# Quantised feed-forward passes divided among VectorE, ScalarE and GpSimd, and the input fetched in the stage before its use

### Which function is being tuned?

```python
def fp4_quant_dequant(x):                      # blocks of 16 along the last dim
    xb = x.reshape(shape[:-1] + (shape[-1] // BLOCK, BLOCK))
    scale = jnp.maximum(jnp.max(jnp.abs(xb), axis=-1, keepdims=True) / 6.0, 1e-12)
    xn = xb / scale
    idx = jnp.searchsorted(_MID, jnp.abs(xn))  # grid 0, .5, 1, 1.5, 2, 3, 4, 6
    return (_GRID[idx] * jnp.sign(xn) * scale).reshape(shape)
...
    gate = fp4_linear(x, w_gate)               # both operands quantised; 128 -> 352
    y = fp4_linear(x, w_up)
    h = jax.nn.silu(gate) * y
    return fp4_linear(h, w_down)               # 352 -> 128
...
    x = x + 0.5 * _L0_ffn_ref(_layernorm(x), w_gate, w_up, w_down)
    x = x + _L0_attn_ref(_layernorm(x), ...)
    x = x + 0.5 * _L0_ffn_ref(_layernorm(x), w_gate, w_up, w_down)
```

### What does the change do?

Each feed-forward stage now has three hidden batches (three, three and two tiles). For the second half of x and the first two hidden batches VectorE makes the scales, the scaled values, the exponent masks and the rounding; ScalarE makes the magic number of the rounding as a Relu, and GpSimd the last multiplication by the scale. The first half of x and the last hidden batch stay on VectorE alone. GpSimd also normalises four of the eight rows of tiles. The first batch's x is fetched in the weight stage; a final feed-forward stage writes its result into a tile `y`, stores that, and fetches the other batch's x into `x_sb` behind the store, in both turns of the loop.

```diff
-    HIDDEN = ((0, 5), (5, NT))
+    HIDDEN = ((0, 3), (3, 6), (6, NT))
...
+def quantise_front(link, v, src, amax, scale, rscale, xs, magic):
...
+    link(v.tensor_reduce(amax, by_block(src), AX_X, ALU.max, apply_absolute_value=True))
+    link(v.tensor_scalar(scale, amax, 1.0 / 6.0, 1e-12, ALU.mult, ALU.max))
+    link(v.reciprocal(rscale, scale))
+    link(v.scalar_tensor_tensor(out=by_block(xs), in0=by_block(src), scalar=1.0 - 2.0 ** -24,
+                                in1=rscale.unsqueeze(2).to_broadcast([P, n, QBLOCK]), op0=ALU.mult, op1=ALU.mult))
+    return (lambda: v.tensor_scalar(magic.bitcast(U32), xs.bitcast(U32), 0x7F800000, None, ALU.bitwise_and),
+            lambda: v.tensor_scalar(xs.bitcast(U32), xs.bitcast(U32), 1, None, ALU.bitwise_or))
...
                     if final:
                         sp.wait_ge(x_updated, len(HIDDEN))
-                        sp.dma_start(out[b].rearrange("(t p) d -> p t d", p=P), x_sb[:, :, :]).then_inc(stored, 16)
+                        sp.dma_start(out[b].rearrange("(t p) d -> p t d", p=P), y[:, :, :]).then_inc(stored, 16)
+                        sp.dma_start(x_sb[:, :, :], x[1 - b].rearrange("(t p) d -> p t d", p=P)).then_inc(loaded, 16)
                         sp.wait_ge(stored, 16)
+                        sp.wait_ge(loaded, 16)
...
+                    def back(j):
...
+                        dve.wait_ge(magic_ready, j + 1)
+                        steps.link(v.scalar_tensor_tensor(out=x, in0=m, scalar=ROUND, in1=x, op0=ALU.add, op1=ALU.add))
+                        v.scalar_tensor_tensor(out=x, in0=x, scalar=ROUND, in1=m, op0=ALU.subtract,
+                                               op1=ALU.subtract).then_inc(rounded, 1)
...
+                    whole(xn[:, 0:HB * D], xq[:, 0:HB * D], 0).then_inc(xq_ready, 1)
+                    dve.wait_ge(pool_rows, 1)
+                    front(0)
+                    back(0)
+                    for t in range(3):
+                        hidden(t)
+                    dve.wait_ge(hid_done, 3)
+                    dve.wait_ge(xq_ready, 1)
+                    front(1)
+                    hidden(3)
+                    back(1)
+                    hidden(4)
+                    hidden(5)
+                    dve.wait_ge(hid_done, 6)
+                    dve.wait_ge(x_scaled, 1)
+                    front(2)
+                    hidden(6)
+                    back(2)
+                    hidden(7)
+                    update(0)
...
+                    whole(hid[:, lo:], hq[:, lo:], 0).then_inc(last_hq_ready, 1)
+                    update(1)
+                    update(2)
...
+                @block.gpsimd
...
+                    for t in range(HB, NT):
+                        ins = g.tensor_scalar(rows[:, t, :], x_sb[:, t, :], mv[:, t, 0:1], rstd[:, t:t + 1],
+                                              ALU.subtract, ALU.mult)
+                    ins.then_inc(pool_rows, 1)
+                    for j, (lo, hi, src, dst) in enumerate(SHARED):
...
+                        pool.wait_ge(rounded, j + 1)
...
+                        g.tensor_tensor(dst[:, lo:hi].rearrange("p (n e) -> p n e", e=QBLOCK),
+                                        x.rearrange("p (n e) -> p n e", e=QBLOCK),
+                                        scale[:, k, 0:n].unsqueeze(2).to_broadcast([P, n, QBLOCK]),
+                                        ALU.mult).then_inc(done, 1)
...
+                        a.activation(m, m, ACT.Relu, bias=minus_round[:, 0:1], scale=ROUND).then_inc(magic_ready, 1)
...
+                    copy_x(0)
+                    magic_of(0)
+                    sigmoid(0)
+                    sigmoid(1)
+                    copy_x(1)
+                    sigmoid(2)
+                    sigmoid(3)
+                    sigmoid(4)
+                    magic_of(1)
+                    for t in range(5, NT - 1):
                         sigmoid(t)
+                    magic_of(2)
+                    sigmoid(NT - 1)
                     for t in range(NT):
                         copy_hidden(t)
...
+            sp.dma_start(x_sb[:, :, :], x[0].rearrange("(t p) d -> p t d", p=P)).then_inc(x_in, 16)
```

More of the change, by code:

```diff
@@ L101, in quantise, with by_block @@
     return v.tensor_tensor(by_block(dst), by_block(xs), over_block(scale), ALU.mult)
+def quantise_front(link, v, src, amax, scale, rscale, xs, magic):
+    n = src.shape[1] // QBLOCK
+    amax, scale, rscale = amax[:, 0:n], scale[:, 0:n], rscale[:, 0:n]
+    def by_block(x):
+        return x.rearrange("p (n e) -> p n e", e=QBLOCK)
+    link(v.tensor_reduce(amax, by_block(src), AX_X, ALU.max, apply_absolute_value=True))
[5 more added lines that the diff above has]
+            lambda: v.tensor_scalar(xs.bitcast(U32), xs.bitcast(U32), 1, None, ALU.bitwise_or))
 def macaron_kernel(nc, x, wq, wk, wv, wpreT, wpostT, mem_k, mem_v, head_scale, wg, bg, wo,
@@ L121, in macaron_kernel @@
     HB = 4
-    HIDDEN = ((0, 5), (5, NT))
-    HW = max(t1 - t0 for t0, t1 in HIDDEN)
+    HIDDEN = ((0, 3), (3, 6), (6, NT))
+    HW = HB
+    ROUND = 1.5 * 2.0 ** 22
     ICH = chunks(I)
-    assert D == P and 2 * DH == P and H * G == P
+    assert B == 2 and D == P and 2 * DH == P and H * G == P
     all_sems = []
@@ L155, in macaron_kernel, with layer_norm @@
         setup_weights(nc, ctx, sb, ps, sem, ident, mix_pre, mix_post, row_sel, row_mask, wpreT, wpostT,
-                      w_gate, w_up, w_down, w_gu_dram, w_dn_dram, I, ICH, BLK_X, BLK_H, G, H)
+                      w_gate, w_up, w_down, w_gu_dram, w_dn_dram, I, ICH, BLK_X, BLK_H, G, H, x, x_sb)
         first_loop_sem = len(all_sems)
-        def layer_norm(v, link, rows, stats, mv, std, rstd, xn, var_ready, std_ready):
+        def layer_norm(v, link, rows, stats, mv, std, rstd, xn, var_ready, std_ready, rstd_ready=None):
             for t in rows:
@@ L168, in layer_norm @@
             nc.vector.wait_ge(std_ready, 1)
-            link(v.reciprocal(rstd[:, :], std[:, :]))
+            if rstd_ready is not None:
+                v.reciprocal(rstd[:, :], std[:, :]).then_inc(rstd_ready, 1)
+                nc.vector.wait_ge(rstd_ready, 1)
+                rows = range(HB)
+            else:
+                link(v.reciprocal(rstd[:, :], std[:, :]))
             for t in rows:
@@ L187, in ffn @@
                 xn = sb(f, nm + "xn", [P, NT * D])
-                xs = sb(f, nm + "xs", [P, HW * I])
-                magic = sb(f, nm + "magic", [P, HW * I])
+                xs = sb(f, nm + "xs", [P, 2, HW * I])
+                magic = sb(f, nm + "magic", [P, 2, HW * I])
+                minus_round = sb(f, nm + "minus_round", [P, 1])
                 xq = sb(f, nm + "xq", [P, NT * D])
                 hq = sb(f, nm + "hq", [P, NT * I])
-                amax = sb(f, nm + "amax", [P, HW * BLK_H])
-                scale = sb(f, nm + "scale", [P, HW * BLK_H])
-                rscale = sb(f, nm + "rscale", [P, HW * BLK_H])
+                amax = sb(f, nm + "amax", [P, 2, HW * BLK_H])
+                scale = sb(f, nm + "scale", [P, 2, HW * BLK_H])
+                rscale = sb(f, nm + "rscale", [P, 2, HW * BLK_H])
                 xqT = sb(f, nm + "xqT", [P, NT, P])
@@ L202, in ffn @@
                 dp = ps(f, nm + "dp", [P, 2 * BANK])
-                loaded = sem(nm + "loaded")
+                loaded = sem(nm + "loaded") if final else None
+                y = sb(f, nm + "y", [P, NT, D]) if final else None
                 weights_in = sem(nm + "weights_in")
@@ L221, in ffn @@
                 stored = sem(nm + "stored")
+                rstd_ready = sem(nm + "rstd_ready")
+                pool_rows = sem(nm + "pool_rows")
+                round_ready = sem(nm + "round_ready")
+                powers_ready = sem(nm + "powers_ready")
+                magic_ready = sem(nm + "magic_ready")
+                rounded = sem(nm + "rounded")
+                x_scaled = sem(nm + "x_scaled")
+                last_hq_ready = sem(nm + "last_hq_ready")
+                SHARED = [(HB * D, NT * D, xn, xq)] + [(t0 * I, t1 * I, hid, hq) for t0, t1 in HIDDEN[:-1]]
                 block = f.enter_context(nc.Block())
@@ L226, in _ @@
                 def _(sp):
-                    if first:
-                        sp.dma_start(x_sb[:, :, :], x[b].rearrange("(t p) d -> p t d", p=P)).then_inc(loaded, 16)
                     sp.dma_start(w_gu[:, :], w_gu_dram).then_inc(weights_in, 16)
@@ L241, in _, with whole, front @@
                     steps = Counter(dve, dve_step)
-                    if first:
-                        dve.wait_ge(loaded, 16)
                     steps.link(layer_norm(v, steps.link, range(NT), stats, mv, std, rstd,
-                                          xn[:, :].rearrange("p (t d) -> p t d", d=D), var_ready, std_ready))
-                    def on_grid(src, dst, n):
-                        return quantise(steps.link, v, src, dst, amax, scale, rscale, xs[:, 0:n], magic[:, 0:n])
```

(76 more changed lines are left out.)

### What does the profiler show before the change?

One profiled execution on the slowest core, in us unless ns is written; L12 is line 12 of the kernel. 1 busy time (PEld: TensorE's weight loads), 2 busy tenths in 40 slices (PEclk: granted clock), 3 DMA queues, 4 the chain that ended last, 5 costly groups with the idle time before them and its releaser, 6 DMA issues. The chain is left out here.

```text
span 1784.6 us, 59486 instructions
## 1 busy us (share of the span) xinstructions
PE 1203.9 (67%) x21809; PEld 825.4 (46%) x21809; DVE 1389.0 (78%) x4593; ACT 1186.8 (66%) x2741; POOL 814.6 (46%) x2223
## 2 busy tenths in 40 slices
PE   1579456777777778665534883677777787777664
PEld 0434245555554455455323442555554455445553
DVE  5756167889999999985856561787899999999757
ACT  1256256788989999873112562677899999988721
POOL 0000167777776666651000001776777767656500
PEclk9789656789989998878766995566999999988677
DMA  3032234556667676520030503345566676764000
GB/s 98 11 129 67 49 71 101 118 136 144 168 160 173 177 178 156 121 44 21 0 98 0 171 25 64 85 103 123 140 146 168 167 178 170 171 162 99 21 20 12
DMA packets 247512, 189.43 MB, mean 106 GB/s; under 512 B 119696, under 2 KB 243280, under 8 KB 247136
## 3 DMA queue, kind: packets, MB, share of 16 engines
q1 hardware_dynamic: 247136, 184.91, 42.3%
HBM read 94.62 MB, written 90.21 MB: 104 GB/s over the span
## 5 line engine op out<-in xcount | busy, mean ns | idle before, releaser
L936 POOL TENSOR_SCALAR a_first<-a_z_tab,a_sigma,a_mv 128x2 f32<-128x2 f32 x240 | 218.6, 911 | 136.5 <-DVE a_sigma L1138 135.9
L1352 PE MATMUL a_at_ps<-a_post,a_probs 64*64 64x64 f32 x10176 | 253.7, 251 | 25.0 <-ACT a_attnT L1251 23.2
L1304 PE MATMUL a_qk_ps<-kT,qT 64*64 64x257 f32 (+14 forms) x2048 | 208.5, 484 | 54.0 <-ACT a_stage L1204 35.8
L1321 PE MATMUL a_mix_ps<-a_regrouped,mix_pre 64*64 64x4 f32 (+62 forms) x2064 | 199.9, 461 | 45.4 <-DMA a_regrouped<-score_scratch 28.9
L1352 PEld LDWEIGHTS a_at_ps<-a_post,a_probs 64*64 64x64 f32 x10176 | 211.9, 160 | 32.1 <-ACT a_attnT L1251 22.2
L1204 ACT ACTIVATE a_stage<-a_qk_ps 128x514 f32<-128x514 f32 (+14 forms) x256 | 156.4, 611 | 91.7 <-DMA score_scratch<-a_stage 56.5
L1227 ACT ACTIVATE a_unused<-a_mixed,a_negt 128x76 bf16<-128x76 f32 (+29 forms) x240 | 180.4, 752 | 52.4 <-POOL a_negt L947 48.3
L1337 PE MATMUL a_o_ps<-a_ones,a_hit 128*1 128x1 f32 x480 | 45.2, 163 | 251.8 <-issue 167.3
L1016 DVE TENSOR_SCALAR_CACHE_REDUCE a_mixed<-a_mix_ps 128x20 f32<-128x20 f32 (+51 forms) x256 | 179.1, 699 | 34.1 <-PE a_mix_ps L1325 33.6
L1251 ACT ACTIVATE a_attnT<-a_at_ps 128x1024 f32<-128x1024 f32 (+7 forms) x256 | 174.6, 682 | 38.9 <-PE a_at_ps L1352 38.0
L920 POOL MEMSET a_ones<- 128x1 f32 x2 | 0.2, 100 | 433.9 <-POOLq L415 433.9
(11 more groups left out here) (156 smaller groups left out, 2608.8 us busy)
## 6 DMA issues: line engine op xcount, KB each, us to landing
score_scratch<-a_stage SPq DMA_DIRECT2D x64, 128.5 KB, 2.5
gate_scratch<-p_gates SPq DMA_DIRECT2D x16, 512.0 KB, 2.6
q_scratch<-p_q_out SPq DMA_DIRECT2D x32, 256.0 KB, 3.5
a_gate_u<-gate_scratch SPq DMA_DIRECT2D x32, 256.0 KB, 3.9
score_scratch<-a_stage SPq DMA_DIRECT2D x32, 241.0 KB, 3.5
qT<-q_scratch SPq DMA_DIRECT2D x60, 128.0 KB, 3.0
score_scratch<-a_stage SPq DMA_DIRECT2D x32, 225.0 KB, 3.2
score_scratch<-a_stage SPq DMA_DIRECT2D x32, 209.0 KB, 3.2
```

The costliest lines, as they stand in the source:

```text
L936: g.tensor_scalar(first[:, k, :], z_tab[:, t, :], cell(sigma, t), mv[:, k, 0:1], ALU.mult, ALU.subtract).then_inc(threshold[0], 1)
L1304: ins = te.matmul(qk_ps[64 * c:64 * c + 64, k, 0:n], qT[64 * k:64 * k + 64, p, :], kT[64 * k:64 * k + 64, p, a0:a0 + n], start=True, stop= ...
L1321: ins = te.matmul(mix_ps[64 * b:64 * b + 64, c, 0:n], mix_pre[half_rows, :], slot(t)[half_rows, b, n1 * r:n1 * r + n], start=True, stop=no ...
L1352: ins = te.matmul(at_ps[64 * k:64 * k + 64, b, 64 * j:64 * j + 64], probs[half_rows, t % PROBS, a0 + 64 * k:a0 + 64 * k + 64], post[half_r ...
```

### What were the times without the change?

| what | us |
|---|---|
| three runs: median (lowest to highest) | 1792.03 (1790.41 to 1794.44) |
| the profiled execution: its own time | 1786.3 |
| its span in the profile | 1784.6 |
| VectorE busy | 1389.0 (78%) |
| TensorE busy | 1203.9 (67%) |
| ScalarE busy | 1186.8 (66%) |
| GpSimd busy | 814.6 (46%) |
| eight normalising passes of a feed-forward stage (128x128 each, VectorE, L171) | 2.14 |

### Did it help?

Run time went down by 1.1%.

The changed kernel takes 1770.97 us, median of four runs (1767.44 to 1773.61), against 1791.22 us for the kernel before on the same chip (four runs, 1787.62 to 1794.44): a ratio of 0.9887 with a 95% interval of 0.9863 to 0.9911, so 20 us less. The profiled execution took 1771.65 us, its span is 1770.0 us.

What follows compares the result with a forecast made beforehand. VectorE was taken to bound the four feed-forward stages. About 4 us a stage, 16 us in all, plus 5.6 us from the fetches, took 1792 us to about 1770 us, range 1760 to 1783.

Steps and rivals of the forecast that it cites:

- VectorE as the bound: In each feed-forward stage VectorE sets the time, busy 48.16 of 58.47 us; 4.6 and 1.1 us leave, 1.5 us is added.
- GpSimd's passes were hidden from VectorE: In the feed-forward stages GpSimd's passes lie beside other VectorE work and should cost no time; no size given.
- The step that failed: Per feed-forward stage, work leaving VectorE counts in full, 4.6 plus 1.1 us, toward a net gain of about 4 us.
- The magic pass: In the shared quantisations, it leaves VectorE: 1.08 us per 1760 columns, within the 4.6 us a stage for both passes.
- The last multiplication: In the shared quantisations, it leaves VectorE: 1.99 us per 1760 columns, within the 4.6 us a stage for both passes.
- the first addition would stall behind ScalarE: Per stage, the first batch's addition waits for down matmuls whose copies stand behind ScalarE's last Relu and sigmoid: 1.5 us.
- The gain at the end: At each stage's end, a last batch of two tiles instead of three shortens the 5.67 us idle time by 1.8 us.
- The waits for the Relu: In the feed-forward stages, waits for ScalarE's Relu count against the gain; no size given.
- about 4 us: Net gain forecast for each of the four feed-forward stages, 16 us in all.
- The fetches: Fetching x earlier saves 4.8 us at the start and 2.8 between batches, less some 2 at the end: 5.6 us.
- The load put behind the store in the last turn: At the kernel's end, a needless fetch of x in the loop's last turn costs some 2 us.
- The other side: Each Relu between sigmoids forces table loads, six of 1.28 us a stage, 31 us in all, ending at 1801; slower 0.06.

### Why was the prediction right in the sum and wrong in its parts?

The forecast was 1770 us, the kernel takes 1770.97 us, against 1791.22 us before.

**The main cause** is the work handed from VectorE to GpSimd. The new order and the fetches with every pass on VectorE leave the four feed-forward stages at 231.9 us, against 232.8 us before, and the kernel takes 0.9961 (0.9938 to 0.9983) of the time before. With GpSimd's passes added, the normalising and the last multiplication, and the magic number still on VectorE, the stages take 212.2 us and the kernel 0.9879 (0.984 to 0.9917); with ScalarE's Relu as well, as changed, 216.1 us and 0.9887. Of the 19.7 us between the first two, 15.7 us are work that VectorE no longer does; its waits for the additions fell by 6.4 us, its waits for sigmoids grew by 2.7 us. The 6.4 us go with TensorE's clock: it did the last twelve down matmuls (the products with w_down) of every stage at 1.2 GHz in the one trace and at 2.4 GHz in the other. How the 19.7 us divide between GpSimd's two kinds of passes was not run apart; with its normalising and the Relu, but the last multiplication on VectorE, the stages take 222.0 us.

**VectorE as the bound** held, and its work came down as forecast: 5.7 us off and 1.5 us on, 4.2 us, against 4.4 us measured (48.2 to 43.8 us a stage). GpSimd's passes were hidden from VectorE, as forecast: in none of the four stages does VectorE wait for GpSimd.

**The step that failed** is that what leaves VectorE was counted in full, and only waits at the additions were priced against it. In the four stages VectorE's work fell by 17.7 us and its waits for the additions by 3.2 us, but it waited 4.5 us longer for sigmoids and for the Relu. The magic pass, 1.6 of the 4.6 us by the forecast's own rows, brought nothing that shows in the time of the kernel: with it back on VectorE the median is 1763.64 us against 1770.97 us, with overlapping intervals, and the stages of the profiled execution were not longer but 3.9 us shorter in sum. TensorE's clock is part of this. With the magic number on VectorE the last twelve down matmuls took 1.60 us, at 2.4 GHz, in all four stages; in the changed kernel they did so in one stage, and took 2.93 us, at 1.2 GHz, in three. At the higher clock a stage takes 51.4 us with the Relu on ScalarE (this one, and one in the trace with the fetches put back as before) and 52.6 to 53.5 us without it, so there the Relu is worth about the 1.7 us of work that it takes from VectorE. Whether the Relu brings the lower clock about, by delaying the copies that stand behind it on ScalarE and with them the first down matmuls, no run settles; in the one stage at the higher clock the copies stand behind it too. The last multiplication, with the rest of the change in place, was worth less than its duration too: back on VectorE it made 3.05 us more work a stage and 0.1 to 0.9 us more time in three of the stages; in the other one, where TensorE's clock also differed, it was 4.2 us.

**The waits.** That the first addition would stall behind ScalarE came about in three stages, 1.10 us measured and 1.5 us forecast. In the remaining one it did not, with the same order of work on ScalarE: the down matmuls of the first batch, with the transposes between them, took 2.84 us there, all at 2.4 GHz, and 4.24 us in the second stage, at a mean granted clock of 0.60. The gain at the end was close in the second stage: the last wait fell from 5.6 to 4.2 us, 1.4 us instead of 1.8. The waits for the Relu, named without a price, were 0.4 us a stage. Not seen was that VectorE, arriving earlier, would wait longer for the first sigmoids, 3.5 us instead of 2.4 us in the second stage. Three of the stages gained 3.62, 3.36 and 3.12 us where about 4 us were forecast. The remaining one gained 6.67 us because its first and last down matmuls ran at TensorE's higher clock, which nobody forecast; it made up what the others lacked, 16.8 us against 16. That is luck: four stages at the mean of the other three would have given 13.5 us.

**The fetches** were forecast as 4.8 + 2.8 - 2 = 5.6 us and measured as 5.0 + 2.3 - 2.7 = 4.6 us; with the fetches alone the gaps of the trace shrank by 4.5 us. The load put behind the store in the last turn costs 0.7 us more than estimated.

**The other side**, a table load around each Relu, did not come: in the trace a sigmoid follows a Relu with no load between.

### What carries over to other kernels?

Work taken off the engine that bounds a stage is not yet the gain; go through its waits, since an engine that arrives earlier waits longer for what has not moved: here 17.7 us of work left VectorE in four stages, and 4.5 us came back as waits for ScalarE. Before a pass is handed over, look at what stands behind it on the engine that gets it: on ScalarE it was the copies that feed the down matmuls, on GpSimd only its own next pass. And before the stages of two kernels are compared, compare TensorE's clock in them: here it decided whether the kernel with the magic number on VectorE looked better or worse than the changed one. Batches cut finer cost a chain of fixed overheads (1.6 us of VectorE a stage here) and can starve the matmuls behind them (one wait of 2.4 us), unless other work is put between the parts of the chain.

### What did the runs show of the hardware?

The same stage of the changed kernel takes 54.9 or 51.4 us, by the clock that TensorE is granted (0.50 of full speed is 1.2 GHz, 1.00 is 2.4 GHz). The windows of its second and third stage, over the down matmuls of the first batch and then around the last ones, and the timeline of the same:

```profile
874.87:879.11 4.24, 4.24 (x21) 4.03 (x21) 3.20 (x4) 0.93 (x4) 1.89 (x1) 0.60 0.00 0
940.56:943.40 2.84, 2.83 (x21) 2.49 (x21) 2.77 (x4) 0.93 (x4) 0.48 (x1) 1.00 0.00 0
889.00:892.00 3.00, 2.17 (x11) 1.88 (x9) 0.42 (x1) 0.00 (x0) 0.00 (x0) 0.50 0.00 0
952.40:955.00 2.60, 1.60 (x12) 1.41 (x12) 0.51 (x3) 0.54 (x3) 0.00 (x0) 1.00 0.00 0
```

```profile
874.87 1.32 PE L471 MATMUL f_dp<-f_w_dn,f_hqT 128*128 128x128 f32 x6 [1.83 <-ACT f_hqT L405]
...
886.71 1.54 PE L462 MATMUL f_tp<-ident,f_hq 128*128 128x128 f32 x6 [3.31 <-DVE f_hq L101]
888.25 2.93 PE L471 MATMUL f_dp<-f_w_dn,f_hqT 128*128 128x128 f32 x12
...
940.56 0.94 PE L471 MATMUL f_dp<-f_w_dn,f_hqT 128*128 128x128 f32 x6 [2.25 <-ACT f_hqT L405]
...
951.22 0.87 PE L462 MATMUL f_tp<-ident,f_hq 128*128 128x128 f32 x6 [0.93 <-DVE f_hq L101]
952.40 1.60 PE L471 MATMUL f_dp<-f_w_dn,f_hqT 128*128 128x128 f32 x12 [0.30 <-ACT f_hqT L405]
```

Behind 3.31 us of idle time the last twelve matmuls ran at 1.2 GHz (0.50) and took 2.93 us, behind 0.93 us at 2.4 GHz (1.00) and took 1.60 us. The idle time just ahead does not tell the two apart by itself: the first batch's matmuls ran in part at the lower clock behind 1.83 us, and all at the higher one behind 2.25 us. The last addition waited 4.18 us in the one case and 2.50 us in the other; the rest of the 3.6 us between the stages lies earlier, in the 1.10 us wait, which the third stage does not have, and in 0.9 us of waits for sigmoids.

GpSimd takes 1.99 us for the last multiplication of 1056 columns where VectorE takes 1.26 us, and 0.8 to 1.0 us for a normalising pass of 128 columns where VectorE takes about 0.3 us. While GpSimd normalises, VectorE's own passes can stretch: in the first stage after,

```profile
27.91 3.24 POOL L360 TENSOR_SCALAR f_xn<-x_sb,f_mv,f_rstd 128x128 f32<-128x128 f32 x4 [3.07 <-DVE f_rstd L191]
...
30.48 0.87 DVE L94 SCALAR_TENSOR_TENSOR f_xs<-f_xn,f_rscale 128x512 f32<-128x512 f32 x1
...
36.14 0.69 DVE L117 SCALAR_TENSOR_TENSOR f_xs<-f_xn,f_rscale 128x512 f32<-128x512 f32 x1
```

the same operation takes 0.87 us beside GpSimd's passes and 0.69 us after them. In the fourth stage it is the other way: GpSimd's four passes take 3.92 us and VectorE's instruction 0.69 us, with 0.13 us lost in the one behind it. The Trainium skill's page "SBUF — State Buffer", section "Who interferes with whom", says that a VectorE instruction with two SBUF inputs and a GpSimd instruction that reads SBUF contend for a shared port, and that the order of issue decides which of them blocks. The trace agrees: in the first stage GpSimd's last pass starts at 30.36, ahead of VectorE's instruction at 30.48, and VectorE loses 0.18 us; in the fourth VectorE's starts at 1712.83, ahead of GpSimd's at 1712.90, and that pass takes 1.36 us where it took 0.79 us in the first.
